# Causal mask as one GpSimd selection per round, layer 1's rounds in one exponential, another order of pieces

**Profile.** One profiled execution on the slowest core, in us unless ns is written; L12 is line 12 of the kernel. 1 busy time (PEld: TensorE's weight loads), 2 busy tenths in 40 slices (PEclk: granted clock), 3 DMA queues, 4 the chain that ended last, 5 costly groups with the idle time before them and its releaser, 6 DMA issues. The chain is left out here.

```text
span 1157.3 us, 18114 instructions
## 1 busy us (share of the span) xinstructions
PE 942.8 (81%) x6622; PEld 448.6 (39%) x6629; DVE 725.1 (63%) x2075; ACT 569.3 (49%) x833; POOL 166.3 (14%) x138
## 2 busy tenths in 40 slices
PE   3567878889888898888888869788888879798966
PEld 1122233333333343334444435344444444354444
DVE  3385566576665766657667466575758585766574
ACT  1466755646556555565644434354544536354411
POOL 1000011112111121011211112110101111111123
PEclk9798999999999999998999989998999999999989
DMA  5211211303113030130301302113040404031202
GB/s 198 71 42 33 74 74 33 124 14 106 38 32 124 10 121 27 33 124 1 138 20 48 109 1 71 68 32 107 5 135 1 138 1 138 2 95 36 65 1 73
DMA packets 51940, 74.22 MB, mean 64 GB/s; under 512 B 3312, under 2 KB 49200, under 8 KB 49392
## 3 DMA queue, kind: packets, MB, share of 16 engines
q1 hardware_dynamic: 51824, 72.75, 19.3%
HBM read 55.47 MB, written 17.27 MB: 63 GB/s over the span
## 5 line engine op out<-in xcount | busy, mean ns | idle before, releaser
L437 ACT ACTIVATE prob<-ps 128x1024 f32<-128x1024 f32 (+3 forms) x512 | 421.6, 863 | 241.2 <-PE ps L973 122.4
L987 PE MATMUL ps<-prob,vals 128*32 128x512 f32 (+3 forms) x2048 | 247.8, 557 | 18.7 <-ACT prob L437 7.4
L969 PE MATMUL ps<-q_st,k_st 32*128 32x512 f16 (+3 forms) x1024 | 145.8, 355 | 27.6 <-ACT prob L437 20.8
L827 DVE SCALAR_TENSOR_TENSOR work<-work,ps 128x512 f32<-128x512 f32 x136 | 93.4, 686 | 111.8 <-ACT work L492 111.1
L492 ACT ACTIVATE work<-ps 128x512 f32<-128x512 f32 x136 | 81.3, 598 | 152.5 <-PE ps L1095 151.9
L1115 PEld LDWEIGHTS ps<-down,work 128*128 128x128 f32 x1088 | 143.9, 196 | 25.9 <-issue 9.9
L1115 PE MATMUL ps<-down,work 128*128 128x128 f32 x1088 | 147.0, 281 | 1.0 <-POOL work L412 1.0
L412 POOL TENSOR_TENSOR work<-work 128x512 f32<-128x512 f32 x56 | 74.5, 1330 | 460.9 <-DVE work L833 460.9
L1093 PE MATMUL ps<-f_hi,up_hi 128*128 128x512 f16 x272 | 110.8, 407 | 29.4 <-DVE vals L606 8.6
L412 POOL TENSOR_TENSOR work<-work,gate_cols 128x512 f32<-128x512 f32 x56 | 74.2, 1326 | 399.7 <-DVE work L833 392.3
L1094 PE MATMUL ps<-f_lo,up_hi 128*128 128x512 f16 x272 | 109.1, 401 | 0.0
(11 more groups left out here) (174 smaller groups left out, 944.3 us busy)
## 6 DMA issues: line engine op xcount, KB each, us to landing
k_st<-k_rows SPq DMA_DIRECT2D x16, 512.0 KB, 4.1
q_st<-q_rows SPq DMA_DIRECT2D x16, 512.0 KB, 3.9
work<-g_rows SPq DMA_DIRECT2D x4, 2048.0 KB, 7.4
gate_cols<-g_rows SPq DMA_DIRECT2D x4, 2048.0 KB, 7.9
work<-g_rows SPq DMA_DIRECT2D x4, 1536.0 KB, 7.1
gate_cols<-g_rows SPq DMA_DIRECT2D x4, 1536.0 KB, 7.7
k_rows<-khi SPq DMA_DIRECT2D x32, 128.0 KB, 2.3
q_rows<-qhi SPq DMA_DIRECT2D x32, 128.0 KB, 3.0
```

The source lines that it names most:

```text
L437: A(prob[:, j % 3, 2 * half:2 * half + 2, q0:SEQ], ps[:, 2 * half:2 * half + 2, q0:SEQ], ACT.Exp, scale=SCORE_SCALE[layer]).then_inc(sems[ ...
L827: V.scalar_tensor_tensor(u[:, k % 2, :], th[:, k % 2, :], 1.0, ps[:, AB, :], ALU.add, ALU.mult).then_inc(a_read, 1)
L969: last = mm(ps[:, hh, q0:SEQ], k_st[head, own, g, kb * P:(kb + 1) * P], q_st[head, own, g, q0:SEQ], start=True, stop=not layer)
L987: last = mm(ps[32 * hh:32 * hh + 32, OB, q0:SEQ], vh, prob[:, j % 3, hh, q0:SEQ], start=kb == 0, stop=kb == NT - 1)
```

**Timings so far.**

| what | before |
| --- | --- |
| median of 3 runs | 1158.05 us (1157.87 to 1164.5) |
| the profiled execution | 1159.41 us, span 1157.3 us |
| busy: TensorE matmuls | 942.8 us (81%) |
| busy: VectorE | 725.1 us (63%) |
| busy: ScalarE | 569.3 us (49%) |
| busy: GpSimd | 166.3 us (14%) |
| exponentials (L437), 512 | 421.6 us busy, mean 863 ns |
| values matmuls (L987), 2048 | 247.8 us busy |
| scores matmuls (L969), 1024 | 145.8 us busy, mean 355 ns |
| mask matmuls (L973), 512 | 73.7 us busy, mean 226 ns |
| GpSimd products for the experts (L412), 56 + 56 | mean 1330 and 1326 ns |

**Reference program.**

```python
x = x + L0_attn(layernorm(x))   # full softmax, latent q and kv, rotary; 16 heads of 8
x = x + L0_ffn(layernorm(x))    # 8 experts, top 2, and 2 shared
x = x + L1_attn(layernorm(x))   # below
x = x + L1_ffn(layernorm(x))    # 6 experts, top 2, and 1 shared

def L1_attn(x):                 # q: 16 heads, k and v: 4 heads, each used by 4
    qkv = ternary_linear(x, w_qkv)
    q, k = rope(rms_norm(q)) * q_gain, rope(rms_norm(k))
    scores = einsum('bqhd,bkhd->bhqk', q, kr) / sqrt(8)
    scores = where(tril(ones((512, 512))), scores, -inf)
    y = einsum('bhqk,bkhd->bqhd', softmax(scores), vr)
    return ternary_linear(rms_norm(y), w_proj)
```

**Change tried.** Layer 1's rounds no longer add the mask in PSUM. The four score matmuls of a round are followed by one exponential over four heads (layer 0 keeps two of two heads), and then GpSimd sets the probabilities above the diagonal to zero in place, in one selection over the four 128x128 blocks; the values matmuls wait for it. Two bf16 tiles and their making go away. The pieces of all stages, in both layers, are issued at other half rounds.

```diff
+PARTS = (2, 1)
 ...
 PLAN = dict(
     weights=(
-        {12: "w_split", 20: "w_ternary", 24: "w_turn"},),
+        {2: "w_split", 8: "w_ternary", 12: "w_turn"},),
     prepare=(
-        {3: "a_stats", 5: "a_norm", 8: "a_turn", 9: "a_latent", 13: "a_rope_k a_key a_split_k a_value",
-         15: "a_rope_q", 17: "a_query", 21: "a_split_q", 24: "a_norms", 27: "a_peak", 28: "a_flag", 31: "a_shift"},
-        {2: "a_stats", 5: "a_norm", 7: "a_turn", 9: "a_qkv", 11: "a_square", 13: "a_rms", 15: "a_rope",
-         17: "a_gain", 18: "a_transpose a_split_k a_split_q", 31: "a_shift"}),
+        {3: "a_stats", 4: "a_norm", 7: "a_turn a_latent", 9: "a_rope_k", 13: "a_key", 14: "a_split_k a_value",
+         15: "a_rope_q", 17: "a_query", 20: "a_split_q", 26: "a_norms", 28: "a_peak", 31: "a_flag a_shift"},
+        {1: "a_stats", 4: "a_norm", 6: "a_turn", 10: "a_qkv a_square", 15: "a_rms a_rope", 17: "a_gain",
+         18: "a_transpose a_split_k a_split_q", 31: "a_shift"}),
     gather=(
-        {0: "f_out01", 4: "f_out23", 5: "f_turn f_project", 6: "f_stats", 8: "f_norm", 10: "f_split",
-         12: "f_logits", 14: "f_scores", 18: "f_choose0", 20: "f_choose1", 23: "f_choose2", 25: "f_gates"},
-        {4: "f_out01 f_out23", 6: "f_turn f_rms", 8: "f_project", 9: "f_stats", 11: "f_norm", 12: "f_split",
-         15: "f_logits f_scores", 18: "f_choose0", 21: "f_choose1", 24: "f_choose2", 26: "f_gates"}),
+        {0: "f_out01", 3: "f_out23", 5: "f_turn f_project", 7: "f_stats", 8: "f_norm", 10: "f_split",
+         12: "f_logits", 16: "f_scores", 19: "f_choose0 f_choose1", 24: "f_choose2", 27: "f_gates"},
+        {0: "f_out01", 3: "f_out23", 4: "f_turn", 6: "f_rms", 7: "f_project f_stats", 10: "f_norm",
+         11: "f_split", 14: "f_logits", 15: "f_scores", 18: "f_choose0", 20: "f_choose1", 24: "f_choose2",
+         28: "f_gates"}),
     experts=(
-        {1: "x", 4: "x", 7: "x x", 14: "x x", 19: "x", 22: "x", 25: "x", 27: "x", 29: "x_last"},
-        {1: "x", 5: "x", 11: "x", 13: "x", 17: "x", 19: "x", 25: "x", 26: "x_last"}))
+        {1: "x", 5: "x x", 9: "x", 15: "x x", 20: "x", 23: "x", 25: "x", 27: "x", 29: "x_last"},
+        {1: "x", 3: "x", 9: "x", 10: "x", 17: "x", 19: "x", 22: "x", 25: "x_last"}))
 ...
-        future = sb("future", [P, P], BF16)
-        identb = sb("identb", [P, P], BF16)
 ...
-            rounds=dict(scores_full=(32, 32), probs_made=(32, 32), values_added=(16, 16),
+            rounds=dict(scores_full=(PARTS[0] * ROUNDS, PARTS[1] * ROUNDS), probs_made=(PARTS[0] * ROUNDS, PARTS[1] * ROUNDS),
+                        probs_masked=(0, ROUNDS), values_added=(16, 16),
 ...
+                    def mask(i, j):
+                        kb = j % NT
+                        pool.wait_ge(sems["probs_made"], at("probs_made", i, j + 1))
+                        d = prob[:, j % 3, :, kb * P:(kb + 1) * P]
+
+                        nc.gpsimd.affine_select(out=d, in_=d, compare_op=ALU.is_ge, fill=0.0, base=0,
+                                                pattern=[[0, GH], [1, P]], channel_multiplier=-1)\
+                            .then_inc(sems["probs_masked"], 1)
 ...
+                            if s["rounds"] == 1 and half % 2 == 0:
+                                mask(i, half // 2)
 ...
-                        act.wait_ge(sems["scores_full"], at("scores_full", i, 2 * j + half + 1))
-                        A(prob[:, j % 3, 2 * half:2 * half + 2, q0:SEQ], ps[:, 2 * half:2 * half + 2, q0:SEQ], ACT.Exp,
+                        heads = GH // PARTS[layer]
+                        some = slice(half * heads, (half + 1) * heads)
+                        act.wait_ge(sems["scores_full"], at("scores_full", i, PARTS[layer] * j + half + 1))
+                        A(prob[:, j % 3, some, q0:SEQ], ps[:, some, q0:SEQ], ACT.Exp,
                           scale=SCORE_SCALE[layer]).then_inc(sems["probs_made"], 1)
 ...
-                            if s["rounds"] is not None:
+                            if s["rounds"] is not None and j % 2 < PARTS[s["rounds"]]:
                                 exponentials(i, s["rounds"], j // 2, j % 2)
 ...
                         g, kb = divmod(j, NT)
                         own = part(i, "rounds")
                         q0 = kb * P if layer else 0
-                        for half in range(2):
+                        heads = GH // PARTS[layer]
+                        for part_ in range(PARTS[layer]):
                             if j:
-                                pe.wait_ge(sems["probs_made"], at("probs_made", i, 2 * (j - 1) + half + 1))
-                            elif i and slots[i - 1]["rounds"] is not None:
-                                pe.wait_ge(sems["probs_made"], at("probs_made", i - 1, 2 * ROUNDS))
-                            for hh in (2 * half, 2 * half + 1):
+                                pe.wait_ge(sems["probs_made"], at("probs_made", i, PARTS[layer] * (j - 1) + part_ + 1))
+                            elif slots[i - 1]["rounds"] is not None:
+                                pe.wait_ge(sems["probs_made"],
+                                           at("probs_made", i - 1, PARTS[slots[i - 1]["rounds"]] * ROUNDS))
+                            for hh in range(part_ * heads, (part_ + 1) * heads):
                                 head = slice(32 * hh, 32 * hh + 32)
                                 last = mm(ps[:, hh, q0:SEQ], k_st[head, own, g, kb * P:(kb + 1) * P],
-                                          q_st[head, own, g, q0:SEQ], start=True, stop=not layer)
-                            if layer:
-                                for hh in (2 * half, 2 * half + 1):
-                                    last = mm(ps[:, hh, q0:q0 + P], future[:], identb[:], start=False, stop=True)
+                                          q_st[head, own, g, q0:SEQ], start=True, stop=True)
                             last.then_inc(sems["scores_full"], 1)
 
                     def values(i, layer, j):
                         g, kb = divmod(j, NT)
                         q0 = kb * P if layer else 0
-                        pe.wait_ge(sems["probs_made"], at("probs_made", i, 2 * j + 2))
+                        if layer:
+                            pe.wait_ge(sems["probs_masked"], at("probs_masked", i, j + 1))
+                        else:
+                            pe.wait_ge(sems["probs_made"], at("probs_made", i, PARTS[layer] * (j + 1)))
                         if kb == 0 and g:
                             pe.wait_ge(sems["heads_copied"], at("heads_copied", i, g))
                         elif kb == 0 and i and slots[i - 1]["rounds"] is not None:
```

More of the change, by code:

```diff
@@ L345, in _ @@
                             if i and slots[i - 1]["rounds"] is not None:
-                                sp.wait_ge(sems["scores_full"], at("scores_full", i - 1, 2 * ROUNDS))
+                                sp.wait_ge(sems["scores_full"], at("scores_full", i - 1, PARTS[slots[i - 1]["rounds"]] * ROUNDS))
                             if numbers[i] == 0:
@@ L889, in _ @@
                                         step(V.tensor_copy(blockones[:], blocks))
-                                        step(V.tensor_copy(identb[:], ident))
-                                        step(V.tensor_copy(future[:], causal))
                                         settle()
```

**Predicted.** The prediction took layer 1's rounds as bound by the order of TensorE's work: 1158 us less 69 us leaving its stream, plus 35 us of new waits, gives 1124 us, range 1094 to 1160.

**Effect.** Slower: a run takes 0.6% more time than it did.

The changed kernel takes 1166.65 us (median of 20 runs, 1164.49 to 1174.56) against 1159.24 us for the kernel before (20 runs): ratio 1.006, 95% interval 1.0043 to 1.0077. It is slower, by a little. Predicted was 1124 us.

What follows compares the result with a forecast made beforehand.

Steps and rivals of the forecast that it cites:

- a gain of 69 us in TensorE's stream: Layer 1's rounds: mask matmuls leaving save 56 us, better overlap of score matmuls perhaps 13 us; ceiling about 69 us.
- 35 us for new waits: Layer 1's rounds: waits for exponential and selection, and VectorE held up, together cost 0.27 us a round, 35 us.
- the other order of pieces: Both layers: issuing the pieces at other half rounds was taken as fitted to the mask change, worth nothing by itself.
- what leaves TensorE's stream counts: Layer 1's rounds: the order of TensorE's work bounds them, as it is busy 403.9 of 472 us.
- the exponential's part of the 35 us: Layer 1: next scores wait for one exponential of four heads; about 0.4 us lost in rounds without a filling piece.
- The selection: GpSimd, layer 1: priced 1.0 us; its hop before the values matmuls shows in rounds without a piece.
- VectorE held up by GpSimd: GpSimd's work delays VectorE: a 128x24 operation took 1.27 us beside a product; counted within the 35 us.
- The way to slower that was named: Layer 1: selections of 2 us or more queue behind products, values wait 0.7 us a round, 90 us; 1179 us.

**Why the prediction was wrong.**

Forecast were 1124 us, from a gain of 69 us in TensorE's stream less 35 us for new waits, and nothing for the order of the pieces. Measured were 1166.65 us, ratio 1.006 (1.0043 to 1.0077), outside the range and on the other side.

**The main cause: the other order of pieces was taken to be worth nothing by itself, and one piece of it costs 24 us.** The new order, put alone on the kernel before, makes it 1179.5 us, ratio 1.0182. It gains about 21 us in layer 0 (its last slot ends at 561.1 us, not 582.5) and loses twice that in layer 1. The largest single piece of the loss is `a_stats` of layer 1, the statistics of the next sequence. It was moved to half round 1, ahead of the expert piece in VectorE's program, while the load that it reads goes out later than before. In four slots of the changed kernel VectorE stands 5.4 to 7.0 us for that load, the expert piece behind it can't free its PSUM banks, and TensorE stands 6.2 to 7.8 us. With `a_stats` moved to half round 4 and nothing else touched, the changed kernel takes 1142.46 us, ratio 0.986 (0.9812 to 0.9908): that one piece turns a gain of 1.4% into a loss of 0.6%, and it is 24 of the 43 us between the forecast and the measured time. The new order as a whole is no loss beside the changed mask: with the old order the changed kernel takes 1183.72 us, 17 us more than with the new one. The Trainium skill, page "PSUM — Partial Sum Buffer", section "Engine vs sequencer instructions", says that the queues of ScalarE, VectorE and GpSimd are strict first in, first out. The trace of the changed kernel agrees: the two operations of the expert piece start at 849.80 us, right after the statistics piece that began at 848.28 us, though the matmuls and ScalarE's result that they read were there by 844.

**The step "what leaves TensorE's stream counts" failed too.** It rested on TensorE being busy 403.9 of 472 us. The stream shrank by more than forecast, by 0.58 us in a round of 128 columns (0.75 to 0.17) where I had 0.54. Yet with the old order, and the mask matmuls and the selection both left out, the kernel takes 1164.46 us against 1162.52 us before, ratio 1.0004 (0.9979 to 1.0028): the change that should have given the ceiling of 69 us, less the exponential's part of the 35 us, gave nothing. TensorE was busy 291.6 us instead of 335.8 in the same 398 us of layer 1. It waited 90 us instead of 59 for VectorE, whose pieces stand at fixed places of the rounds, and 12.8 us instead of 2.4 for exponentials. Its granted clock fell from 0.94 to 0.88, and the same matmul took 442 ns in the mean instead of 418; the forecast had no term for the clock. In the new order the same removal, without a selection, is worth 31 us (1179.5 to 1148.56). So a saving on TensorE is worth what the order of the pieces lets through. Which part the one exponential takes back, and which the missing matmuls, was not tried apart.

**The selection: its size was off one way, its hop the other.** It was priced 1.0 us and takes 0.636 us. But taken out, the changed kernel gains 18 us (1148.56 us), and in the old order 19 us (1183.72 to 1164.46; by the ratios, 1.0217 and 1.0004, rather 25). That is 0.14 to 0.19 us a round over 128 rounds, for a hop that is mostly hidden: TensorE waits for the selection 13 times, 8.6 us in all, in the changed kernel, and 27 times, 25.2 us in all, with the old order. The rest of the 18 us comes by other ways, of which the next paragraph shows one. My 35 us for all of the new waits was of the right kind and, with the exponential's wait, of the right order; it is not what made the forecast wrong.

**VectorE held up by GpSimd was seen rightly, and it is not small.** In the changed kernel an operation of 128x4 took 1.13 us beside a product, and two more 0.55 us each beside two selections in a row, where it takes 0.16 us alone:

```profile
856.96 1.28 POOL L422 TENSOR_TENSOR work<-work 128x512 f32<-128x512 f32 x1 [10.47 <-DVE work L847]
857.13 1.13 DVE L574 SCALAR_TENSOR_TENSOR rs<-rs 128x4 f32<-128x4 f32 x1
858.19 1.22 POOL L398 TENSOR_SCALAR_AFFINE_SELECT prob<-prob 128x512 f32<-128x512 f32 x2
858.29 0.55 DVE L575 TENSOR_TENSOR rs<-rs 128x4 f32<-128x4 f32 x1
858.87 0.55 DVE L576 SCALAR_TENSOR_TENSOR rs<-rs 128x4 f32<-128x4 f32 x1
859.46 0.16 DVE L574 SCALAR_TENSOR_TENSOR rs<-rs 128x4 f32<-128x4 f32 x1
```

In 398 us of layer 1 the lines L575 and L576 have a mean of 216 ns, against 162 ns for the same operations with the selection left out: 36 each, 4 us in all. Those are two lines only. The fourth to the seventh slot of layer 1 hold the same pieces in every kernel; here they are in the changed kernel, and in the one without the selection:

```profile
core 0: us, PE busy (x) PEld busy (x) DVE busy (x) ACT busy (x) POOL busy (x), PEclk, DMA share, GB/s
770.70:1049.60 278.90, 189.30 (x1429) 96.76 (x1428) 178.30 (x517) 113.73 (x144) 72.05 (x92) 0.84 0.19 58
```
```profile
763.50:1031.60 268.10, 188.91 (x1428) 97.15 (x1424) 169.66 (x516) 113.77 (x144) 32.74 (x28) 0.85 0.20 60
```

VectorE is busy 8.6 us longer beside the selections (178.30 and 169.66), where the four slots take 10.8 us longer; with the old order it is 10.9 us (177.2 and 166.3). How the selection's price is shared between the hop and the slower VectorE was not tried apart. The Trainium skill, page "SBUF — State Buffer", section "Who interferes with whom", says that a VectorE instruction with two SBUF inputs contends with a GpSimd instruction that reads SBUF, and that the later one blocks. The trace agrees: the operation that starts at 857.13 us ends at 858.26, with the product that began before it (858.24).

**The way to slower that was named did not happen.** It had selections of 2 us behind the products, values waiting in every round, and 1179 us. Selections take 0.636 us, and TensorE waits for them 13 times in layer 1's 128 rounds.

What stays open: the new order with `a_stats` mended and the old mask takes the time of before (ratio 1.0018) though layer 0 is some 21 us ahead. So layer 1 still loses about as much there. The same four slots of layer 1, in the kernel before and in this one:

```profile
792.10:1041.00 248.90, 211.66 (x1682) 109.56 (x1680) 166.79 (x517) 118.29 (x208) 36.26 (x28) 0.95 0.21 65
```
```profile
781.20:1042.40 261.20, 224.92 (x1682) 114.79 (x1680) 166.51 (x517) 120.77 (x208) 32.63 (x28) 0.88 0.20 62
```

The slots take 12.3 us longer, and TensorE stands no longer in them (36.3 and 37.2 us). The same 1682 matmuls keep it busy 13.3 us longer, at a granted clock of 0.88 instead of 0.95. What in the new order brings the clock down wasn't tried.

**What to carry to other kernels.**

When engines run fixed programs that interleave several stages, an order of pieces is part of the change and has a price of its own: for every piece that waits for a transfer, ask when the transfer is issued and what stands behind the piece on its engine. An engine busy 85% of a stretch isn't yet the bound of it: here its stream lost 44 us of busy time in 398 us, and the time did not move. Look at the granted clock beside the busy time, since a stretch can lose without one more wait. Price a removal by the waits that would be next, and test the order and the operation apart, since either one alone made this kernel about 2% slower, while together they lost 0.6%, and with one piece moved gained 1.4%.

**What the runs showed of the hardware.**

Four score matmuls on four groups of 32 rows, with nothing between them, held the stream for 0.17 us in a round of 128 columns; two pairs with mask matmuls between them held it for 0.75 us. GpSimd's selection over 128x512 in float32 takes 636 ns, half of its product of the same size (1280 ns). In 632 to 1030 us it was 0.94 before, 0.88 with the old order and neither mask matmuls nor selection, 0.83 in the changed kernel with its waits, 0.87 with `a_stats` later. It doesn't go by the idle time alone: with the new order, `a_stats` later and the old mask, TensorE was busy 338.3 of these 398 us, before 335.8, and the clock was 0.85. Right after the wait of 6.2 us eight transposes took 1.94 us (granted clock 0.50), and the same eight after a wait of 0.38 us took 1.07 us (1.00).
